# Three chained 3x3 convolutions: the first ring's copies moved from VectorE to ScalarE, one small matmul placed a convolution later

**Profile.** The page is one execution under the profiler, slowest core; times in us unless marked ns, Lnnn a source line. Parts: engine busy times, 40 slices in busy tenths (PEclk is TensorE's granted clock), DMA queues, the critical chain, the costliest instruction groups (busy, mean ns, idle before and its releaser), DMA issues. The chain is left out here.

```text
span 4847.5 us, 126300 instructions
## 1 busy us (share of the span) xinstructions
PE 4411.3 (91%) x43186; PEld 2810.0 (58%) x43186; DVE 3693.8 (76%) x5717; ACT 2549.6 (53%) x4890; POOL 1718.5 (35%) x1963
## 2 busy tenths in 40 slices
PE   4999999999999999999999999995777667899999
PEld 2555555555555554555555545554666567788887
DVE  5777877778777787787877777777888798665555
ACT  2666656566666565666666556664777300233333
POOL 4455454554545545455454554543000000000000
PEclk9999999999999999999999999997999887899999
DMA  5867667676676766766767667678888899799999
GB/s 141 198 150 181 167 150 190 147 184 167 151 183 168 169 169 149 180 169 165 181 152 186 156 157 186 151 186 257 312 302 312 206 183 185 278 408 408 411 411 393
DMA packets 730988, 1042.28 MB, mean 215 GB/s; under 512 B 149184, under 2 KB 612832, under 8 KB 680928
## 3 DMA queue, kind: packets, MB, share of 16 engines
q1 hardware_dynamic: 658064, 1011.11, 74.9%
q10 hardware_dynamic: 72784, 29.63, 2.5%
HBM read 746.67 MB, written 293.88 MB: 215 GB/s over the span
## 5 line engine op out<-in xcount | busy, mean ns | idle before, releaser
L350 PE MATMUL bank<-ring_B,w_now 128*64 128x512 f16 (+1 forms) x14283 | 3100.7, 378 | 86.9 <-DVE ring_B L292 61.2
L350 PE MATMUL bank<-ring_A,w_now 128*64 128x512 f16 (+1 forms) x14283 | 3100.7, 378 | 0.0
L350 PEld LDWEIGHTS bank<-ring_B,w_now 128*64 128x64 f16 x14283 | 1551.9, 110 | 1530.1 <-issue 81.6
L350 PEld LDWEIGHTS bank<-ring_A,w_now 128*64 128x64 f16 x14283 | 1551.8, 110 | 3.5
L288 ACT COPY ring_B<-ring_A 64x516 f32<-64x516 f32 x1059 | 657.8, 621 | 943.0 <-DVE ring_A L574 912.1
L574 DVE SCALAR_TENSOR_TENSOR ring_A<-bank,ring_A 128x512 f16<-128x512 f32 (+1 forms) x1027 | 700.6, 682 | 468.0 <-ACT ring_A L418 448.6
L418 ACT ACTIVATE ring_A<-bank 128x512 f16<-128x512 f32 (+1 forms) x1027 | 601.9, 586 | 278.7 <-PE bank L350 276.9
L728 POOL TENSOR_TENSOR ring_A<-xn,ring_A 128x512 f16<-128x512 f32 x515 | 586.1, 1138 | 94.6 <-POOL xn L726 93.0
L1421 DVE SCALAR_TENSOR_TENSOR i_ot<-i_ob,i_bias_bc,i_xt 128x512 f32<-128x512 f32 x512 | 365.7, 748 | 281.5 <-DMA i_xt<-x 170.2
L1365 PE MATMUL i_ob<-i_back,i_u 128*128 128x256 f32 x2048 | 528.0, 380 | 5.0 <-DVE i_ot L1421 5.0
L290 ACT COPY ring_B<-ring_A 64x516 f32<-64x516 f32 x705 | 438.4, 622 | 8.1
(11 more groups left out here) (161 smaller groups left out, 5068.9 us busy)
## 6 DMA issues: line engine op xcount, KB each, us to landing
f_xt<-x SPq DMA_DIRECT2D x128, 1024.0 KB, 6.8
i_xt<-x SPq DMA_DIRECT2D x128, 1024.0 KB, 16.0
out<-i_ot SPq DMA_DIRECT2D x128, 1024.0 KB, 14.2
st_in_A<-in_x SPq DMA_DIRECT2D x65, 1024.0 KB, 7.3
st_in_B<-in_x SPq DMA_DIRECT2D x65, 1024.0 KB, 7.8
x_in_A<-in_x SPq DMA_DIRECT2D x324, 192.0 KB, 3.9
res_A<-in_x SPq DMA_DIRECT2D x324, 192.0 KB, 5.2
res_B<-in_x SPq DMA_DIRECT2D x324, 192.0 KB, 5.0
```

The lines of the kernel that those rows point to most:

```text
L350: last = nc.tensor.matmul(dst[64 * half:64 * half + 64, 0:nb * IMG], w_now[n][:, w, 64 * dx:64 * dx + 64], r[side][:, kind, s0:s0 + nb, dx ...
```

**Old kernel.**

- median of 3 runs: 4859.74 us (4851.97 to 4865.74)
- the profiled execution: 4849.25 us, its span 4847.5 us
- busy: TensorE, VectorE, ScalarE, GpSimd: 4411.3, 3693.8, 2549.6, 1718.5 us
- convolutions in the span: up to about 3290 us
- mean granted TensorE clock: 0.966 of full speed

**Task.**

```python
def _L0_conv_ref(x, w_c1, w_c2, weight1, weight2, weight3):
    gap = x.mean(axis=(2, 3))
    h = jax.nn.relu(gap @ w_c1.T)
    coeff = (h @ w_c2.T).reshape(B, OUT_CH, E)
    coeff = jax.nn.softmax(coeff / TEMPERATURE, axis=2)
    ...
    w1 = assemble(weight1)
    w2 = assemble(weight2)
    w3 = assemble(weight3)
    out = _dyn_conv(x, w1)
    out = _dyn_conv(out, w2)
    out = _dyn_conv(out, w3)
    return out
...
x = x + _L0_conv_ref(_gn(x), L0_conv_w_c1, L0_conv_w_c2, L0_conv_weight1, L0_conv_weight2, L0_conv_weight3)
x = x + _L1_conv_ref(_gn(x), L1_conv_weight, L1_conv_bias)
```

**Patch.** The first ring's copy (`b_ring(0, ...)`) goes from VectorE to ScalarE, where it stands between the first conversion and the copy of the second ring. TensorE's `group_mean` matmul of step 27 goes from behind convolution 0 to behind convolution 1, and VectorE's `take_dev` from behind `lo(1)` to behind `lo(2)`.

```diff
@@ TensorE
-                step(n0, 27, ((group_mean, k1), None, (moments, k1)))
+                step(n0, 27, (None, (group_mean, k1), (moments, k1)))
@@ ScalarE
             def step(n0, t, edges=False):
-                m, down = (k % NCH for k in (t, t - 1))
+                m, up, down = (k % NCH for k in (t, t + 1, t - 1))
                 hi(1, m, m if edges else None, n0 + t)
+                b_ring(0, up % SLOTS, n0 + (t + 1))
                 b_ring(1, m % SLOTS, n0 + t)
...
             softmax_exp(0)
+            b_ring(0, 0, 0)
             step(0, 0, True)
@@ VectorE
-            def b_ring(n, slot, count):
-                dve.wait_ge(lo_ready[n], count + 1 + 1)
-                dve.wait_ge(conv_done[n], count - 2 + CREDIT)
-                copy_b(nc.vector.tensor_copy, n, slot).then_inc(b_ready[n], 1)
...
                 lo(1, m, m if edges else None, n0 + t)
-                if extra is not None and t != NCH:
+                if extra is not None and t not in (27, NCH):
                     extra[0](*extra[1:])
-                b_ring(0, up % SLOTS, n0 + (t + 1))
                 if t:
                     lo(2, down, down if edges else None, n0 + (t - 1))
-                if extra is not None and t == NCH:
+                if extra is not None and t in (27, NCH):
                     extra[0](*extra[1:])
...
-            b_ring(0, 0, 0)
             install(0, 0, 1)
```

More of the change, by code:

```diff
@@ L599, in step @@
             def step(n0, t, x1_args=None, edges=False, extra=None):
-                m, up, down = (k % NCH for k in (t, t + 1, t - 1))
+                m, down = (k % NCH for k in (t, t - 1))
                 lo(1, m, m if edges else None, n0 + t)
-                if extra is not None and t != NCH:
+                if extra is not None and t not in (27, NCH):
                     extra[0](*extra[1:])
-                b_ring(0, up % SLOTS, n0 + (t + 1))
                 if t:
                     lo(2, down, down if edges else None, n0 + (t - 1))
-                if extra is not None and t == NCH:
+                if extra is not None and t in (27, NCH):
                     extra[0](*extra[1:])
```

**Effect.** Faster: a run takes 0.72% less time than it did.

| | before | after |
|---|---|---|
| median | 4861.88 us (4847.57 to 4865.74, 6 runs) | 4824.03 us (4818.27 to 4830.12, 6 runs) |
| the profiled execution | 4849.25 us, span 4847.5 | 4829.22 us, span 4827.3 |
| ratio after / before | | 0.9928, 95% interval 0.9914 to 0.9943 |

The change saves 38 us, 0.7%; the 95% interval of the ratio puts the saving between 28 and 42 us. Forecast: 39 us, 4820.7.

A forecast was written before the change was run, and what follows sets the result against it. TensorE was taken to bound the kernel inside samples, something else each sample end. Gains of 34, 9 and 2 us less a 6 us loss made 39 us, so 4820.7 us against the 4859.74 median; range 4798 to 4850.

The forecast's parts named there:

- The step inside a sample: nothing.: Steps in the middle of a sample: no time changes, ScalarE staying under TensorE by 0.14 to 0.41 us a step.
- GpSimd's chain, 2.1 us each.: Sample ends: GpSimd's serial work starts 1.4 us earlier and loses 0.5 us of contention; 34 us gained over 16.
- The last copy: End of GpSimd's serial work at a sample end: tile 3's copy takes 1.3 us on ScalarE, not 1.48; 0.2 gained.
- The six long sample ends, 1.5 us more each.: Six sample ends where VectorE is late with tile 3's copy after the aggregation: ScalarE avoids this, 9 us gained.
- The clock: left at six.: After long sample-end waits: stretches at 1.2 GHz stay at six; none would give 10 us, all 15 cost 15.
- The first fill, 2 us.: First sample's start: TensorE's 3.4 us wait comes from contended copies; 2 us gained, bounds 0 and 4.
- The group mean, a loss of 6 us.: Step 27: a 0.67 us wait goes, a 1 us wait before the moments comes; 16 x 0.35 us lost.
- the loop over the loads: Inside samples: a late ScalarE delays an output, the load behind it and its own input; judged no longer than now.
- the slow one (ScalarE the bound): Rival, inside samples: ScalarE's waits for GpSimd's low part make it the limit; 4895 us, chance 0.08.
- The dearer copy: Rival, whole kernel: the copy merely costs more on ScalarE and contention does not matter; 4858 us, chance 0.06.
- The wait for the mean: Rival, step 27: the wait merely moves; already in the sum, doubled it costs 6 us; no chance of its own.
- given back at the sample end: Rival: ScalarE, waiting for tile 3, holds up later work and the clock may fall; 4846 us, chance 0.12.

The follow-up runs named there:

- e6_tile31: The kernel before the change, with only the first ring's copy of tile 31 moved to ScalarE; 4810.51 us, ratio 0.9924.
- e7_not31: The kernel before the change, with the first ring's copies of tiles 32, 0, 1, 2 and 3 on ScalarE, tile 31's on VectorE; 4840.28 us, ratio 0.9975.
- e2_mean_only: The kernel before the change, with only the group mean and deviations moved as in the change, the copy staying on VectorE; ratio 0.9969.
- e3_dev_early: The changed kernel with VectorE's three small operations (deviations) back behind the first low part, the group mean still moved; 4792.57 us, ratio 0.9865.
- e12_dev_again: The changed kernel with the deviations back behind the first low part, measured a second time on another kernel's chip; 4788.37 us, ratio 0.9866.
- e9_load_first: The changed kernel with each load of x issued ahead of the store and its wait for an earlier output; 4807.57 us, ratio 0.9913.
- e4_behind: The changed kernel with the first ring's copy on ScalarE placed behind the second ring's own copy; 5310.02 us, 9.3% slower than before.

**Why the prediction was right, and where it was not.**

The direction, the place and the time were right: 4824.03 us measured, 4820.7 forecast. But several terms were off, in opposite directions. That the total agrees to within 1 us (38 saved, 39 forecast) is luck: the parts, as the traces show them, sum to 30 us.

- **The step inside a sample: nothing.** Held for TensorE: 105.26 us for 18 steps before and after. It did not hold for ScalarE, for which I had counted a margin of 0.14 to 0.41 us a step: it now waits for GpSimd in 61 places inside the samples and for TensorE 37 times instead of 468.
- **GpSimd's chain, 2.1 us each.** The mechanism is right: e6_tile31 and e7_not31 each carry their part. Against the conversion of tile 30 (the last matmul of its convolution 0) the copy of tile 31 is done after 2.58 us, before 3.92: 1.34 earlier (forecast 1.4). Contention along the chain gave 0.4 (forecast 0.5). The last copy gave nothing (forecast 0.2): ScalarE's three pieces take 1.34 us and start late by 0.1. Convolution 0 of tile 3 starts 34.05 us after it instead of 35.8: 1.75 us, not 2.1. So the 15 inner ends gave 26 us by this term. That contention between VectorE's copies and GpSimd is real is now seen from both sides: with the copies gone the chain is shorter, and with the copy of tile 31 alone moved it is not. By the rule of the Trainium skill (SBUF — State Buffer, "Who interferes with whom") GpSimd's operations should return to their time alone; they read 0.77 to 0.78, so the trace agrees.
- **The six long sample ends, 1.5 us more each.** Their stretch fell from 38.1 to 34.05, 2.3 us more than the ordinary ones, and with the second fall of the clock a long end took 3.4 us more than an ordinary one (41.0 against 37.6 on average). I had given the aggregation on VectorE as the cause, but an ordinary end has it too, just as long:

```profile
1287.02 1.05 DVE L662 BATCH_NORM_AGGREGATE mv_now<-bn 128x2 f32<-128x198 f32 x1
```

What parts them is the clock. In the six long ends it falls right behind the wait of 2.42 us before tile 0, and convolution 0 of tile 0 takes 2.6 to 3.4 us from its first to its last matmul instead of 1.76. ScalarE's conversion then waits 1.34 us for it, where it waited 0.23 in an ordinary end:

```profile
673.99 0.48 ACT L418 ACTIVATE ring_A<-bank,cst 128x256 f16<-128x256 f32 x1 [1.34 <-PE bank L350]
```

```profile
1276.14 0.48 ACT L418 ACTIVATE ring_A<-bank,cst 128x256 f16<-128x256 f32 x1 [0.23 <-PE bank L350]
```

Behind it VectorE comes to the aggregation 1.6 us later and ends its copy of tile 3 2.2 us later than in the ordinary end, TensorE waits 2.33 us for that copy, and the clock falls a second time. In three more ends the fall comes later, convolution 0 of tile 0 takes 2.1 to 2.2 us, and those ends are 0.2 us longer. The six ends without a fall there are all ordinary. In e2_mean_only three of the 15 inner ends have a fall behind tile 0's wait, and the same three are its long ones. No run holds the clock fixed, so this cause is read from the order of the rows, and not shown by an experiment.
- **The clock: left at six.** Wrong in the good direction, and not apart from the term above: without the wait of 2.42 us before tile 0 there is no first fall, no long end and no second fall. All sample ends now take 35.81 to 35.83 us. The sample end as a whole gives 3.17 us on average, 15 x 3.17 = 48 us, where my two terms made 43: 26 by the chain and 21 by the long ends, where I had put 34 and 9.
- **The first fill, 2 us.** Nothing: convolution 0 of tile 3 starts 22.5 us behind the first matmul in both. TensorE's wait before tile 1 is 1 us shorter, and the one before tile 3 takes it back. A fall of the clock behind it makes the fill end 1 us later in this execution; e3_dev_early, e12_dev_again and e9_load_first fill in the same order and have none there. I named a contended copy from one wait and did not follow what stands behind it.
- **The group mean, a loss of 6 us.** This is the term that failed. The steps 27 to 30 lost 1.12 + 0.19 = 1.3 us each, 21 us. Five samples have a fall of the clock there, and in them the two stretches take 1.8 us more than in the others: 9 of the 21 us. And the cause is not the one that I priced: the moved matmul is a gain of 0.4 us (e2_mean_only). The loss is the copy's, through ScalarE's lag. I wrote that the lag "delays that low part directly; 0 to 0.5, I take 0.15". In the timeline above ScalarE's conversion of tile 27 starts at 1227.60, 1.0 us behind the end of its convolution (1226.22 + 0.38), and the aggregation ends 2.2 us behind it where it ended 0.6 behind it before. Of the 1.54 us that the lag costs step 27, 0.46 stay without the loop, about the upper bound of what I gave the lag; the other 1.08 come from the loop over the loads, which I had found, judged "no longer than now" from one group, and used only as a rival for the whole kernel, not as a size in this term.

Sum of the parts as they were: 48 gained at the inner ends and 2 at the last one, 2 from tile 3 to 9, 21 lost in the steps 27 to 30, 1 in the fill. That is the 30 us by which the convolutions of the profiled execution are shorter. The medians differ by 8 us more, which no part explains; the interval of the ratio (28 to 42 us) holds both.

Of the rivals, the slow one (ScalarE the bound) did not come, though its mechanism runs: e4_behind shows it decide, and e9_load_first shows its loop cost 17 us of step 27 (16 x 1.08). The dearer copy is refuted as a whole, since moving the five contended copies alone gave 0.25%; yet e6_tile31 shows that most of the gain is place and not contention. The wait for the mean did move, and it grew: 12.4 us of it in the samples before, 22.5 before the moments now. The gain was not given back at the sample end: TensorE's single wait before tile 3 is 1.6 us and brings no fall. The new wait of 0.8 us for the weights, which VectorE installs behind a low part that waits 2.6 us for ScalarE, is one that I did not foresee. It moves nothing: convolution 0 of tile 3 starts when GpSimd's chain and the copy behind it are done, 34.05 us after tile 30 in every sample.

**What to carry to other kernels.**

An engine that never delays the bound engine in the steady state can still carry a lag, and the lag is paid where a step has extra work that hangs on it: size it at that step, not on average. Where a serial chain sets the end of a stage, look first for what starts it: one copy of 33, moved by 1.3 us, brought as much as moving all of them. A rare slow case of a wait can be the consequence of an earlier wait and not a cost of its own: compare it with an ordinary case row by row before giving it a term. Small work for the next stage belongs right behind the data that it needs, ahead of anything that waits for another engine.

**What the runs showed of the hardware.**

The sum of TensorE's idle time did not tell where its clock falls. Before the change 9 of 15 inner sample ends have a fall behind a wait of 2.4 us. In e7_not31, with waits of 0.9 and 2.9 us, 10 of 15 have one. In e6_tile31, with 1.7, 0.8 and 0.9 us, and after the change, with 0.2, 0.8 and 1.6 us, none has. In e4_behind TensorE idles 0.5 to 1.4 us before every step between tile 9 and 27, 16 us in 121, and none of its 18 falls lies there. But behind the moments' wait of step 27, 0.8 to 1.5 us after the change, 5 of 16 samples have a fall. The sample ends of e7_not31 have the same waits with and without a fall, so the waits alone do not decide either. Where the limit lies was not tested. And the part of the program behind the convolutions, the same instructions in every kernel here, took 1559.2 to 1573.2 us in thirteen executions: 14 us, over a third of the 38 us that the study was about.
